# A fused four-layer conditioned sequence kernel: the first conditioning group cut to S5's shift and scale, two groups refilled, every engine's order changed

### What does this kernel compute?

```python
# layer 0 (S5 and an MLP)
mod = t @ Wm + bm
shift_a, scale_a, gate_a, shift_ff, scale_ff, gate_ff = jnp.split(mod, 6, axis=-1)
y_mod = _ln(y) * (1 + scale_a[:, None]) + shift_a[:, None]
a_y = _s5(y_mod, ...)
y = y + gate_a[:, None] * a_y
scale_c, shift_c = jnp.split(t @ Wc + bc, 2, axis=-1)
y_norm = _ln(y) * (1 + scale_c[:, None]) + shift_c[:, None]
y_mod = y_norm * (1 + scale_ff[:, None]) + shift_ff[:, None]
y = y + gate_ff[:, None] * (gelu(y_mod @ W1 + b1) @ W2 + b2)
# layer 1: graph attention, relu(self + out of two directions) added to its input
# layer 2: modulated norm, small MLP ("ssm"), gate; modulated norm, MLP ("ff2"), gate
# layer 3: RMS norm and FiLM, attention ("att"); RMS norm and FiLM, MLP ("ff3")
```

### Which lines change?

Group a becomes shift_a and scale_a alone (512 KB). gate_a goes to group r (gate_a, shift_ff, scale_ff, scale_c, 1024 KB as before), and shift_c goes to group q beside gate_ff (768 KB, 512 before). S5's skip and gate wait for r, and ff0's modulation waits for q, where its shift is now made. The order of calls is new on all engines, over the whole kernel. TensorE's number of quiet matmuls stays the same, at other places. The diff is cut to the start, one part of attention and the weight layout.

```diff
@@ -53,7 +53,7 @@
        "film1_scale", "film1_shift", "film2_scale", "film2_shift"]
 MOD_AT = {name: K * n for n, name in enumerate(MOD)}
 NMOD = K * len(MOD)
-MOD_GROUPS = [("a", 0, 2, 3), ("r", MOD_AT["shift_ff"], 2, QUADS), ("q", MOD_AT["gate_ff"], 1, QUADS),
+MOD_GROUPS = [("a", 0, 1, QUADS), ("r", MOD_AT["gate_a"], 2, QUADS), ("q", MOD_AT["shift_c"], 2, 3),
               ("2", MOD_AT["shift_msa"], 3, QUADS), ("3", MOD_AT["film1_scale"], 2, QUADS)]
 GROUP = {g[0]: i for i, g in enumerate(MOD_GROUPS)}
 MOD_WIDE = 3 * P
...
@@ -150,7 +150,7 @@
         quiet = sb("quiet", [P, 512], BF16)
         w_ring = sb("w_ring", [P, RING, PIECE])
         w_gat_k = sb("w_gat_k", [P, K, 2 * D])
-        w_qpart = sb("w_qpart", [P, K, 2 * D])
+        w_qpart = sb("w_qpart", [P, K, 3 * D])
         w_vproj = sb("w_vproj", [P, K, 2 * D])
         stats = sb("stats", [P, NT, 6])
         mv = sb("mv", [P, NT, 2])
...
@@ -412,33 +412,33 @@
             load(X[:, 0:T, :], xv[:, 0:T, :], L["x0"])
             load(first[:, :], A["first"], L["small"])
             load(wmod_a[:, :, :], A["wmod_a"], L["wmod_a"])
+            load(X[:, T:NT, :], xv[:, T:NT, :], L["x1"])
             load(s5_b[:, :, :, :], A["s5_b"], L["s5_b"])
-            load(X[:, T:NT, :], xv[:, T:NT, :], L["x1"])
             load(wmod_r[:, :, :], A["wmod_r"], L["wmod_r"])
             load(s5_c[:, :, :], A["s5_c"], L["s5_c"])
-            load_bias()
             load(w_qpart[:, :, :], A["w_qpart"], L["w_qpart"])
             load_piece(0)
+            load_bias()
             load_piece(1)
             load(wmod_2[:, :, :], A["wmod_2"], L["wmod_2"])
             load_piece(2)
             load(wmod_3[:, :, :], A["wmod_3"], L["wmod_3"])
-            load_piece(3)
-            load_piece(5)
-            load_adj(0)
-            load_piece(4)
-            load_adj(1)
             load(w_vproj[:, :, :], A["w_vproj"], L["w_att"])
             load(w_gat_k[:, :, :], A["w_gat_k"], L["w_gat"])
+            load_piece(4)
+            load_piece(3)
+            load_adj(0)
+            load_adj(1)
+            load_piece(5)
+            load_ssm()
+            load_piece(6)
             load_piece(8)
-            load_piece(6)
+            load_piece(9)
             load_piece(7)
-            load_ssm()
+            load_piece(13)
+            load_piece(11)
+            load_piece(10)
             load_piece(12)
-            load_piece(10)
-            load_piece(11)
-            load_piece(9)
-            load_piece(13)
             store(0)
             store(1)
             store(2)
...
@@ -615,7 +615,7 @@
             def modulate(n, b, to, ready):
                 j = NORMED.index(n)
                 act.wait_ge(xT_psum[b], nth(n, T - 1) + 1)
-                act.wait_ge(mod_ready, {"ff0": GROUP["r"], "ssm": GROUP["2"], "ff2": GROUP["2"]}.get(n, GROUP["3"]) + 1)
+                act.wait_ge(mod_ready, {"ff0": GROUP["q"], "ssm": GROUP["2"], "ff2": GROUP["2"]}.get(n, GROUP["3"]) + 1)
                 for k in range(K):
                     act.activation(to[k], XT[b][:, k * NTOK:(k + 1) * NTOK], ACT.Identity,
                                    bias=MH[:, j, k, b:b + 1], scale=MS[:, j, k, b:b + 1]).then_inc(ready[b], 1)
@@ -702,82 +702,82 @@
             mod_rows("a")
             s5_trig()
             s5_modulate(0)
+            mod_rows("r")
+            s5_scaled()
             s5_diagonal(0)
-            s5_scaled()
-            bias_round()
-            mod_rows("r")
+            mod_rows("q")
+            s5_diagonal(1)
             piece_hi(0)
             s5_modulate(1)
             s5_result(0)
-            mod_rows("q")
-            s5_diagonal(1)
+            bias_round()
             piece_hi(1)
             input_hi("ff0", 0)
             input_full("ff0", 0)
             mod_rows("2")
             gate_rows(1)
-            hidden("ff0", 0, 0)
             piece_hi(2)
             hidden("ff0", 0, 1)
-            piece_hi(3)
             mod_rows("3")
             s5_result(1)
+            hidden("ff0", 0, 0)
             gate_rows(2)
+            piece_hi(3)
+            input_hi("ff0", 1)
+            gate_rows(3)
+            input_full("ff0", 1)
             hidden("ff0", 0, 2)
             hidden("ff0", 0, 3)
-            input_hi("ff0", 1)
-            input_full("ff0", 1)
-            piece_hi(4)
-            gate_rows(3)
             hidden("ff0", 1, 0)
             hidden("ff0", 1, 1)
+            piece_hi(4)
...
@@ -901,7 +901,7 @@
 
             def gate_rows(i):
 
-                pe.wait_ge(mod_ready, GROUP[("a", "q", "2", "2")[i]] + 1)
+                pe.wait_ge(mod_ready, GROUP[("r", "q", "2", "2")[i]] + 1)
                 if i == 1:
                     pe.wait_ge(s5["gout"], B)
                 if i > 1:
@@ -1236,67 +1236,67 @@
 
             first_warm(10)
             front_warm(2)
+            front_warm(2)
             s5_open(0)
+            transposes("s5", 0)
             front_warm(2)
             mod_rows_a()
+            transposes("s5", 1)
             mod_columns("a")
             front_warm(2)
-            transposes("s5", 0)
             front_warm(2)
-            transposes("s5", 1)
+            s5_open(1)
+            s5_in_mm(0)
+            mod_rows_r()
+            front_warm(2)
+            mod_columns("r")
             front_warm(2)
             front_warm(2)
-            front_warm(2)
-            front_warm(2)
-            s5_in_mm(0)
-            s5_open(1)
-            mod_rows_r()
-            s5_skip(0)
+            mod_rows_q()
             transposes("s5", 2)
             gate_rows(0)
-            mod_columns("r")
-            front_warm(2)
             transposes("s5", 3)
+            mod_columns("q")
+            s5_skip(0)
             s5_out_mm(0)
-            mod_rows_q()
             s5_in_mm(1)
-            mod_columns("q")
             s5_skip(1)
             transposes("ff0", 0)
             transposes("ff0", 1)
-            gate_rows(1)
+            front_warm(2)
             mod_rows_2()
             up("ff0", 0, 0, ("hi",), first=True)
             up("ff0", 0, 1, ("hi",), first=True)
+            gate_rows(1)
             mod_columns("2")
-            up("ff0", 0, 0, ("h_lo", "w_lo"), last=True)
             up("ff0", 0, 1, ("h_lo", "w_lo"), last=True)
             s5_out_mm(1)
-            up("ff0", 0, 2, ("hi",), first=True)
             mod_rows_3()
-            up("ff0", 0, 2, ("h_lo", "w_lo"), last=True)
+            up("ff0", 0, 0, ("h_lo", "w_lo"), last=True)
+            gate_rows(2)
+            mod_columns("3")
             up("ff0", 0, 3, ("hi",), first=True)
-            gate_rows(2)
-            up("ff0", 0, 3, ("h_lo", "w_lo"), last=True)
-            mod_columns("3")
-            gate_rows(3)
-            down_hi("ff0", 0, 0)
             transposes("ff0", 2)
             transposes("ff0", 3)
+            up("ff0", 0, 3, ("h_lo", "w_lo"), last=True)
+            gate_rows(3)
+            up("ff0", 0, 2, ("hi",), first=True)
+            up("ff0", 0, 2, ("h_lo", "w_lo"), last=True)
+            up_hi("ff0", 1, 0)
+            up_hi("ff0", 1, 1)
+            down_hi("ff0", 0, 0)
+            up_lo("ff0", 1, 0)
+            up_lo("ff0", 1, 1)
             down_hi("ff0", 0, 1)
-            up_hi("ff0", 1, 0)
-            up_lo("ff0", 1, 0)
-            up_hi("ff0", 1, 1)
-            up_lo("ff0", 1, 1)
             down_lo("ff0", 0, 0)
...
+            att_v(0)
+            att_qk(0, 0)
             att_qk(0, 1)
-            att_qk(0, 0)
             transposes("att", 2)
             transposes("att", 3)
             att_scores(0)
-            att_v(0)
             att_qk(1, 1)
+            att_qk(1, 0)
             att_exT(0)
-            att_qk(1, 0)
             att_out(0)
             att_scores(1)
             att_v(1)
             transposes("ff3", 0)
             transposes("ff3", 1)
...
@@ -1528,10 +1528,10 @@
                 _, first, wide, quads = MOD_GROUPS[i]
                 dve.wait_ge(mod_psum, i + 1)
                 made = PS[3][:, 0:wide * P].rearrange("p (w q r) -> p q w r", w=wide, r=QUAD)[:, 0:quads, :, 0:B]
+                if name == "q":
+                    dve.tensor_copy(qpart[:, :, :], made[:, 2, :, :])
+                    made, quads = made[:, 0:2, :, :], 2
                 n, a = quads * wide, COLS["mod"][0] + first
-                if name == "q":
-                    dve.tensor_copy(qpart[:, :, :].unsqueeze(2), made[:, K:, :, :])
-                    made, quads, n = made[:, 0:K, :, :], K, K
                 return dve.tensor_tensor(mod[:, first:first + n, :].rearrange("p (q w) b -> p q w b", w=wide), made,
                                          cols[:, a:a + n].rearrange("p (q w) -> p q w", w=wide).unsqueeze(3)
                                          .broadcast_to([P, quads, wide, B]), ALU.add)
@@ -1541,16 +1541,18 @@
 
             def mods_a():
                 dve.wait_ge(mod_psum, 1)
```

(166 more changed lines are left out.)

29 lines of the change are left out of this document (13 added, 16 removed).

### Where does the old version spend its time?

One profiled execution on the slowest core, in us unless ns is written; L12 is line 12 of the kernel. 1 busy time (PEld: TensorE's weight loads), 2 busy tenths in 40 slices (PEclk: granted clock), 3 DMA queues, 4 the chain that ended last, 5 costly groups with the idle time before them and its releaser, 6 DMA issues.

```text
span 168.1 us, 3105 instructions; the slowest of 8 cores (165.9 to 168.1 us)
## 1 busy us (share of the span) xinstructions
PE 155.6 (93%) x1147; PEld 137.7 (82%) x1147; DVE 111.4 (66%) x300; ACT 99.7 (59%) x213; POOL 50.1 (30%) x47
## 2 busy tenths in 40 slices
PE   6669999999999998999899999999789989799992
PEld 2336768879999998998789878899679968799992
DVE  0858799847889868999992564858647456415131
ACT  3413627998777626354338649859458367777700
POOL 7201066157110655064356355101510510100000
PEclk9978999999999999999999999999999999999999
DMA  4999996398029300007700300000000000000012
GB/s 123 284 308 344 332 331 245 96 245 323 3 73 304 126 4 0 0 2 209 290 5 0 125 4 0 0 0 4 0 2 0 2 0 4 0 0 0 4 36 89
DMA packets 5070, 16.46 MB, mean 98 GB/s; under 512 B 544, under 2 KB 1696, under 8 KB 4672
## 3 DMA queue, kind: packets, MB, share of 16 engines
q1 hardware_dynamic: 5056, 16.27, 30.1%
HBM read 15.74 MB, written 0.52 MB: 97 GB/s over the span
## 4 chain that ended last, share of the span: by engine, by line
PE 79%; DVE 9%; DMA 4%; issue 2%; ACT 2%; POOL 1%; SPq 1%; DVEq 0%
PE bank L1011 18%; PE bank L1044 17%; PE bank L809 10%; PE bank L822 5%; DMA wmod_a<-in_wmod_a 4%; PE bank L831 4%; PE bank L851 3%; PE bank L1184 3%; PE bank L825 3%; PE bank L863 2%; PE bank L1062 2%; PE bank L1149 2%; PE bank L1074 2%; PE bank L1164 1%; PE bank L935 1%
## 5 line engine op out<-in xcount | busy, mean ns | idle before, releaser
L481 POOL TENSOR_TENSOR w_lo_ff<-w_ring,w_hi_ff 128x1024 fp32r<-128x1024 f32 x10 | 24.3, 2434 | 30.5 <-ACT w_hi_ff L579 30.5
L645 ACT ACTIVATE g_hi<-bank,first 128x256 fp32r<-128x256 f32 x40 | 17.1, 488 | 9.1 <-PE bank L1011 9.0
L1652 DVE TENSOR_TENSOR g_lo<-bank,g_hi 128x512 fp32r<-128x512 f32 x20 | 13.5, 687 | 11.7 <-ACT bank L648 11.7
L488 POOL TENSOR_TENSOR rstd<-var_eps,half_neg 128x2 f32<-128x2 f32 x12 | 8.3, 691 | 39.5 <-DVE var_eps L1442 20.6
L1044 PE MATMUL bank<-w_hi_ff,g_hi 128*128 128x256 f32 x80 | 19.9, 285 | 0.0
L1044 PE MATMUL bank<-w_lo_ff,g_hi 128*128 128x256 f32 x80 | 19.7, 282 | 0.0
L648 ACT ACTIVATE bank<-bank,first 128x256 f32<-128x256 f32 x40 | 16.7, 474 | 0.0
L1044 PEld LDWEIGHTS bank<-w_hi_ff,g_hi 128*128 128x128 f32 x80 | 15.2, 190 | 0.3 <-ACT g_hi L645 0.2
L831 PE MATMUL bank<-quiet 128*128 128x512 bf16 x44 | 14.1, 442 | 1.4 <-POOL quiet L452 1.4
L1044 PEld LDWEIGHTS bank<-w_lo_ff,g_hi 128*128 128x128 f32 x80 | 15.2, 190 | 0.0
L1011 PE MATMUL bank<-h_hi,w_hi_ff 128*128 128x256 f32 x80 | 13.2, 289 | 1.5 <-issue 1.0
(11 more groups left out here) (226 smaller groups left out, 382.9 us busy)
## 6 DMA issues: line engine op xcount, KB each, us to landing
w_ring<-in_piece SPq DMA_DIRECT2D x13, 512.0 KB, 8.1
wmod<-in_wmod SPq DMA_DIRECT2D x1, 1536.0 KB, 17.4
wmod_r<-in_wmod_r SPq DMA_DIRECT2D x1, 1024.0 KB, 11.4
wmod<-in_wmod SPq DMA_DIRECT2D x1, 1024.0 KB, 20.9
adj<-in_adj SPq DMA_DIRECT2D x2, 440.0 KB, 7.9
wmod_a<-in_wmod_a SPq DMA_DIRECT2D x1, 768.0 KB, 7.5
X<-in_x SPq DMA_DIRECT2D x2, 256.0 KB, 5.8
w_qpart<-in_w_qpart SPq DMA_DIRECT2D x1, 512.0 KB, 11.4
```

What stands on the lines that cost most here:

```text
L481: pool.tensor_tensor(piece(w_lo, i), w_ring[:, i % RING, 0:PIECES[i][2]], piece(w_hi, i), ALU.subtract).then_inc(w_lo_ready, 1)
L488: pool.tensor_tensor(rstd[:, own], var_eps[:, own], half_neg[:, :], ALU.pow).then_inc(rstd_ready[b], 1)
L645: act.activation(g_hi[b][:, 2 * j + i, :], bank[:, i * NTOK:(i + 1) * NTOK], MLPS[n][1], bias=col(f"{n}_b1", 2 * j + i)).then_inc(g_ready[ ...
L1652: dve.tensor_tensor(g_lo[b][:, 2 * j:2 * j + 2, :].rearrange("p m n -> p (m n)"), PS[2 + u][:, :], g_hi[b][:, 2 * j:2 * j + 2, :].rearrang ...
```

### How fast was the old version?

| | |
|---|---|
| time, median of 3 (range) | 170.32 us (169.96 to 170.51) |
| profiled execution: its time, span of the slowest core | 169.93 us, 168.1 us |
| spans of the 8 cores | 165.9 to 168.1 us |
| busy: TensorE, VectorE, ScalarE, GpSimd | 155.6, 111.4, 99.7, 50.1 us |
| TensorE busy in 0 to 10, 10 to 20, 20 to 30 us | 5.93, 9.52, 9.78 us |
| TensorE busy in 30 to 60 us | 30.0 us |
| VectorE busy in 10 to 20, 20 to 30 us | 6.68, 9.73 us |
| granted TensorE clock in 10 to 20 us | 0.83 (of 2.4 GHz) |
| DMA rate in the ten slices of 4.2 us from the start | 123 284 308 344 332 331 245 96 245 323 GB/s |
| chain that ended last | PE 79%, DVE 9%, DMA 4% |

### What did the forecast say?

TensorE was taken as the bound, busy 155.6 of 168.1 us, with gains only at its start. 0.8 + 0.9 + 1.6 less 1.5 gave about 1.8 us at ff0, less small waits: 168.6 us, range 166.8 to 170.6.

### Faster or slower?

Faster: a run takes 0.51% less time than it did.

The kernel takes 168.95 us (median of 14 runs, 168.45 to 170.21), against 170.09 us for the kernel before beside it: a ratio of 0.9949, 95% interval 0.9924 to 0.9973. The ratio is that of the means of the fast runs; one slow run of the kernel before, 187.94 us, is left out of it. In a later set, on the chip numbered 1, it took 170.21 us against 170.63 us, ratio 0.9982 (0.9950 to 1.0013). By these ratios it is faster by 0.2 to 0.5%, 0.3 to 0.9 us; the gain is clear of the noise in the first set only. Which chip ran the first set is not recorded.

A forecast was written before the change was run, and what follows sets the result against it.

The forecast's parts named there:

- The smaller first transfer: Start of TensorE: first group shrinks from 768 to 512 KB, so its rows start 0.8 us earlier, near 8.6 us.
- The S5 input product at about 12 us: Front: normalized rows, both transposes and second-half statistics moved forward start the S5 product at about 12 us, not 15.8.
- 1.8 us earlier at ff0: Front's sum at ff0: 0.8 + 0.9 + 1.6 us gained, less 1.5 us of waiting, about 1.8 us.
- two pairs of quiet matmuls fewer: TensorE before ff0: two pairs of quiet matmuls fewer save 0.9 us.
- The other two terms: Before ff0: 1.6 us gained from S5 work pulled into idle time; 1.5 us lost as TensorE waits for two later loads.
- The prediction's rival: Third group, ahead of gate_a's rows, delays S5 and ff0 2 us more; new orders add waits: about 171.3 us; slower 0.16.
- TensorE being packed behind it, this should reach the end: Behind ff0: TensorE is packed, so the gain of about 1.8 us should reach the end, less small new waits.
- small new waits: Reordered middle of the kernel: small new waits take some of the gain at ff0; no size given.

### Why was the prediction right in its time and wrong in its way?

**The time.** 168.6 us was forecast, in a range of 166.8 to 170.6 us; 168.95 us was measured. The gain forecast was 1.7 us, the gain measured 0.3 to 0.9 us in two sets of runs.

**Main cause of the measured gain: the slowest core no longer drops its clock.** The prediction did not have this step. In the kernel before, TensorE stood idle for up to 2.7 us until its first conditioning weights landed, and on some cores its clock then fell from 2.4 to 1.2 GHz between 10 and 15 us. In 55 of 58 timed runs on two chips at least one core did (a mean clock under 0.993), and the slowest core was a fallen one each time; fallen cores took 168.6 us on average, the others 167.2 us. In the kernel after it was 2 of 24 runs. With nothing changed in the kernel before but five pairs of zero matmuls that fill this idle time, the falls were gone in 10 of 10 runs, the slowest core came down from 168.8 to 168.0 us, and the ratio was 0.9949 (0.9922 to 0.9976); the whole change had 0.9949 in its first set of runs and 0.9982 on the chip of the filled kernel. Cores without a fall gained only 0.1 us from the change on that chip (167.2 to 167.1 us), all eight cores 0.5 us on average. The kernel after has less of this idle time, at most 0.34 us in its first profile and 1.27 us in its second, mostly because its first group is smaller and lands earlier. With its own three pairs of zero matmuls taken out it was no slower (169.93 against 170.21 us), and falls came back in only 4 of 9 runs; with those pairs kept and the first group back at 768 KB, 11 of 11 runs had a fall. The Trainium skill, "TensorE: Matmul & The Clock Gate", section "What's actually happening", says that the throttled clock is the default and that activity releases it; the trace agrees, with 0.50 granted behind a stretch that was busy for 0.58 of 2 us.

**The smaller first transfer: right.** 0.8 us was forecast for 256 KB less; the first rows came 0.85 us earlier on the median core (9.20 to 8.35 us).

**The S5 input product at about 12 us: right.** It starts at 12.34 us on the median core. The prediction set this against 15.8 us, which was the slow core with its fallen clock; the median core of the kernel before was at 13.98 us, so the step was 1.6 us and not 4.

**1.8 us earlier at ff0: right in size, in part by luck.** ff0's transposes start 1.9 us earlier on the median core. Of the sum, 0.8 us for the smaller group (0.85 measured) and 0.9 us for two pairs of quiet matmuls fewer held, the second only behind the first rows: 10 quiet matmuls stand between them and ff0 and not 14, while one pair more fills idle time ahead of them. The other two terms were both far too large and cancelled. 1.6 us were to come out of idle time in the S5 part, but the median core of the kernel before had only 1.3 us of it behind the first rows, and the kernel after still has 1.1. 1.5 us were to go to waits for the two later loads, and TensorE waited for them 0.68 us on the worst core of the first profile and not at all on four of the eight.

The front's gain takes both halves of the change. With the new order and the old groups the ratio was 1.0025, and ff0 started at 26.2 us, against 24.8 us with both halves and 27.3 us with neither, in profiles of one chip (each of these two with one further change: a weight piece made later, two pairs of zero matmuls more). With the new groups and the old order the gate and ff0's shift come too late (TensorE waits 1.25 and 1.43 us for them) and the ratio is 1.0084. The prediction's rival, that the third group holds up ff0, is what this last run shows; in the new order TensorE waits for that group for 0.68 us at most.

**"TensorE being packed behind it, this should reach the end": the step that failed.** The prediction had the gain at ff0 reach the end, less small new waits. From ff0's transposes to the end the median core takes 139.3 us after and 137.2 us before, so what it put down as small, and at no figure, was as large as the whole sum:

- 0.55 us by the start of graph attention, and this is no wait: 0.43 us of it is a pair of quiet matmuls that the change moved from the front to behind ff0's first transposes. The prediction counted it as saved. 0.3 us more is lost by ssm, with no new wait of TensorE; what it is stays open.
- 1.05 us between ssm's first product and attention's. In this stretch ScalarE prepares weight piece 10 when its transfer lands, ahead of ssm's second hidden part. Where the transfer comes late, on 5 of 8 cores in the profile of the kernel after, TensorE waits 0.7 to 1.8 us for that hidden part. Where it comes early, on the other 3, GpSimd starts the 2.4 us low part of the piece within 0.35 us of VectorE's normalized rows, these take 2.7 to 2.8 us and not 0.74, and TensorE waits 1.7 to 1.9 us for them. With the piece prepared after the hidden part, both waits were gone on all eight cores and TensorE went from ssm's first product to ff2's in 10.6 us and not 12.5, of which 1.1 us was lost again in ff2. The Trainium skill, "SBUF — State Buffer", section "Who interferes with whom", says that a VectorE tensor_scalar in a two-port mode and a GpSimd operation lock the same port pair for a whole instruction. The trace agrees: the operation on the rows that is caught ends 0.15 us behind GpSimd's end.
- From ff2's first product on the new order takes 61.6 us and the old 60.6; with the old order put back from ssm on, and all of the front new, it was 60.6 again. 0.86 us of this are two pairs of zero matmuls that the change moved from ssm into ff2, so it is no loss of its own: ssm is as much shorter, and that is in the 1.05 us above. Behind attention's first product 0.2 us is lost. The run with the old order put back gained nothing in time (ratio 0.9975), since GpSimd's low part of a weight piece then met the rows on all eight cores.

So the forecast of a faster kernel held by luck: an unseen gain of 0.8 us on the slowest core took the place of 1.8 us that were real at ff0 and lost behind it. The level of the whole change also varied between the two sets of runs (0.9949, 0.9982). In the second, with falls in 1 of 10 runs, the slowest core still took 168.35 us on average, 168.0 in the filled kernel before, because the cores differ more from each other in the new order (the slowest 1.3 us above the mean and not 0.6). Waits for piece 10, and in that profile a wait of 0.77 us for layer 2's conditioning weights on one core, are such differences; which of them sets the end was not tried. The first set has the cores of the kernel before in one execution only, so that the split is shown for the second set and for the filled kernel.

### What carries over to other kernels?

Where the metric is the slowest of several cores, compare the clock and the starts of all of them before summing on one: the slowest core's rows may hold a chance loss that the others don't have. A front that gets faster reaches the end only if the stages behind it take as long as before; time each stage in both traces, and look for operations of VectorE and GpSimd that the shift has moved onto each other, and for calls that wait for a transfer ahead of a call on the path. Filler that is moved and not removed is not saved. Fill an idle time at the start of TensorE before reordering anything: here that alone was worth as much as the whole change.

### What was not expected of the hardware?

- Behind an idle time before the first rows the clock fell on some cores only. In the ten profiles the cores that fell had stood idle for 1.71 to 2.92 us there, and others that had stood for up to 2.12 us did not fall.
- Cores with a fall span 1.4 us more than the others (168.6 against 167.2 us). The slowest of the eight cores came down by 0.8 us (168.8 to 168.0 us) when the falls were filled away.
- Two VectorE operations that take 0.74 us together take 2.7 to 2.9 us if a GpSimd operation of 2.4 us starts within 0.35 us of their start, before or after, and 0.74 us if that starts 0.7 us or more after it, when they have ended (the kernels before and after, piece 10 made later, and the old order from ssm on).
- The first conditioning weights (768 KB) were taken at 8.3 to 9.5 us by the cores of one execution, a spread of 1.2 us from the same issue time.
